# The turn of a fused expert, projection and coefficient stage, put in another order

## The diff under test

- TensorE releases the key and query products (kq) after each of their three banks, ScalarE squares and VectorE reduces each bank by itself, and the root of the norms follows at once.
- The rates are computed half by half in bank 2 instead of banks 0 and 1. ScalarE copies them out, and applies the sigmoid to the copy at the start of the next turn.
- The turn, values and rates of p are ordered anew on TensorE: keys turned, then values, then the turned xn, then the queries turned.
- The last two groups of key dots of a batch are summed and taken a turn later (the new batch `done`), and its coefficients are stored at the head of SP's turn.
- The expert's input xg is normalised, and its bias added, a turn ahead; for the first batch this stands before the turns, and ahead of GpSimd's wait for the stored zeros.
- The products have four slots instead of three, each of 675 columns; `wo` and `b_wide` lie in the space of xn.

```diff
@@ -797,19 +797,18 @@
         w_kq = m.sbuf("w_kq", [128, 2 * D])
         w_v = m.sbuf("w_v", [128, D])
         w_b = m.sbuf("w_b", [128, D])
-        wo = m.sbuf("wo", [128, D])
         ln_cols = m.sbuf("ln_cols", [128, 2])
-        b_wide = m.sbuf("b_wide", [128, TT])
         bwo = m.sbuf("bwo", [128, D])
         var = m.sbuf("var", [128, NTILES])
         tmp = m.sbuf("tmp", [128, NTILES])
         shift = m.sbuf("shift", [128, NTILES])
         xn = m.sbuf("xn", [128, NT, D])
+        wo, b_wide = xn[:, 0, :], xn[:, 1, 0:TT]
         xnT = m.sbuf("xnT", [128, L])
         norm = m.sbuf("norm", [128, NT * 2 * H])
         kqn = m.sbuf("kqn", [128, NT, 2 * D])
         beta = m.sbuf("beta", [128, 2, L])
-        products = m.sbuf("products", [128, 3, L])
+        products = m.sbuf("products", [128, PRODUCTS, NCH * (C - 1)])
 
         inv = m.sbuf("inv", [128, NCH, 2, SUB, SUB])
         out = [m.sbuf(f"out{u}", [128, NCH, NCOEF]) for u in range(2)]
...
@@ -853,8 +852,13 @@
 
         def iterations(body):
 
-            for i in range(-1, B + 1):
-                body(i + 1 if i + 1 < B else None, i if 0 <= i < B else None, i - 1 if i >= 1 else None)
+            def batch(b):
+                return b if 0 <= b < B else None
+            for i in range(-1, B + 2):
+                body(batch(i + 1), batch(i), batch(i - 1), batch(i - 2))
+
+        def product_slot(b, d):
+            return (ND * b + d - 1) % PRODUCTS
 
         with nc.Block() as block:
             @block.sync
...
@@ -876,7 +880,13 @@
                     sp.dma_start(b_sel[:, b, :], io["moe0_be"][bass.ds(e, 1), :].broadcast_to([128, D])
                                  ).then_inc(b_picked[b], 16)
 
-                def body(e, p, k):
+                def body(e, p, k, done):
+                    if done is not None:
+                        sp.wait_ge(s["out_ready"], done + 1)
+                        sp.wait_ge(s["dots_free"], DOTS + NG * (done + 1))
+                        sp.dma_start(coef_dram[done], out[done % 2][:]).then_inc(s["stored"], 16)
+                        sp.wait_ge(s["stored"], 16 * (done + 1))
+                        sp.sem_inc(s["out_free"], 1)
                     if p is not None:
                         sp.wait_ge(s["kqn_ready"], p + 1)
                         sp.dma_start(k_rows_dram[p].rearrange("(t p) d -> p t d", p=TT), kqn[0:TT, :, 0:D]
@@ -887,12 +897,6 @@
                             sp.dma_start(k_turned_dram[w, p % 2, :, :, p // 2, :],
                                          k_rows_dram[p, :, 32 * w:32 * w + 32].rearrange("(c t) k -> t c k", t=C)
                                          ).then_inc(s["turned"], 16)
-                    if k is not None:
-                        sp.wait_ge(s["out_ready"], k + 1)
-                        sp.wait_ge(s["dots_free"], DOTS + NG * (k + 1))
-                        sp.dma_start(coef_dram[k], out[k % 2][:]).then_inc(s["stored"], 16)
-                        sp.wait_ge(s["stored"], 16 * (k + 1))
-                        sp.sem_inc(s["out_free"], 1)
                 iterations(body)
                 sp.wait_ge(s["turned"], 16 * 4 * B)
 
...
@@ -928,29 +932,29 @@
                                             ).then_inc(s["biased"], 1)
 
                 def product(b, d):
-                    if d > 3:
-                        pool.wait_ge(s["dots_psum"], NG * b + LAST[d - 3] + 1)
+                    if d > PRODUCTS:
+                        pool.wait_ge(s["dots_psum"], NG * b + LAST[d - PRODUCTS] + 1)
                     elif b > 0:
-                        pool.wait_ge(s["dots_psum"], NG * (b - 1) + LAST[ND + d - 3] + 1)
+                        pool.wait_ge(s["dots_psum"], NG * (b - 1) + LAST[ND + d - PRODUCTS] + 1)
                     width = C - d
                     keys = k_all[:, b, :].rearrange("p (c t) -> p c t", t=C)
-                    nc.gpsimd.tensor_tensor(products[:, d % 3, 0:NCH * width].rearrange("p (c t) -> p c t", t=width),
+                    nc.gpsimd.tensor_tensor(products[:, product_slot(b, d), 0:NCH * width].rearrange("p (c t) -> p c t", t=width),
                                             keys[:, :, d:C], keys[:, :, 0:width], ALU.mult).then_inc(s["products_ready"], 1)
 
-                def body(e, p, k):
-                    if e is not None:
-                        add_bias(e)
+                def body(e, p, k, done):
                     if k is not None:
-                        for d in range(4, C):
+                        for d in range(3, C):
                             product(k, d)
                     if e is not None and e + 1 < B:
                         weigh(e + 1)
+                        add_bias(e + 1)
                     if p is not None:
                         add_later_bias(p)
                         pool.wait_ge(s["k_taken"], 2 * (p + 1))
-                        for d in range(1, 4):
+                        for d in range(1, 3):
                             product(p, d)
                 weigh(0)
+                add_bias(0)
                 pool.wait_ge(zeros_stored, 2 * 16 * ZERO_PARTS)
                 pool.wait_ge(out_made, 2)
                 pool.sem_inc(s["zeroed"], 1)
...
@@ -987,7 +991,7 @@
                         if first == 0:
                             pe.wait_ge(s["products_ready"], ND * b + d)
                         pe.wait_ge(s["dots_free"], NG * b + n + 1)
-                        nc.tensor.matmul(dots(n), block_sum[:], products[:, d % 3, first * width:last * width],
+                        nc.tensor.matmul(dots(n), block_sum[:], products[:, product_slot(b, d), first * width:last * width],
                                          start=True, stop=True).then_inc(s["dots_psum"], 1)
 
                 def turned(bank, source, sem):
@@ -996,15 +1000,18 @@
                                                  ident[0:TT, 0:TT])
                     mm.then_inc(s[sem], 1)
 
-                def body(e, p, k):
+                def body(e, p, k, done):
                     if p is not None:
                         pe.wait_ge(s["xnT_ready"], 2 * (p + 1))
                         for t in range(NT):
+                            if t == 4:
+                                pe.wait_ge(s["b_copied"], 2 * p)
                             mm = nc.tensor.matmul(psum[t // 2][0:TT, (t % 2) * 2 * D:(t % 2 + 1) * 2 * D],
                                                   xnT[:, t * TT:(t + 1) * TT], w_kq[:], start=True, stop=True)
-                        mm.then_inc(s["kq_psum"], 1)
-                    if k is not None:
-                        key_dots(k, 0, 3)
+                            if t % 2 == 1:
+                                mm.then_inc(s["kq_psum"], 1)
+                    if done is not None:
+                        key_dots(done, 10, 12)
                     if e is not None:
                         pe.wait_ge(s["xg_ready"], NT * (e + 1))
                         if e >= 2:
@@ -1013,7 +1020,7 @@
                             pe.wait_ge(s["y_taken"], 1)
                         turned(3, xg, "xgT_psum")
                     if k is not None:
-                        key_dots(k, 3, 5)
+                        key_dots(k, 0, 3)
                     if e is not None:
                         pe.wait_ge(s["xgT_ready"], 2 * (e + 1))
                         pe.wait_ge(s["w_gated"], e + 1)
@@ -1022,33 +1029,37 @@
                                                   xgT[:, t * TT:(t + 1) * TT], w_sel[:, e, :], start=True, stop=True)
                         mm.then_inc(s["y_psum"], 1)
                     if k is not None:
-                        key_dots(k, 5, 7)
+                        key_dots(k, 3, 5)
                     if p is not None:
+                        pe.wait_ge(s["kqn_ready"], p + 1)
+                        rates(p, 0)
                         if e is not None:
                             pe.wait_ge(s["y_taken"], e + 1)
                         else:
                             pe.wait_ge(s["q_taken"], 2 * p)
+                        turned(3, kqn[:, :, 0:D], "k_psum")
+                    if k is not None:
+                        key_dots(k, 5, 7)
+                    if p is not None:
+                        pe.wait_ge(s["k_taken"], 2 * (p + 1))
                         for half, (lo, hi) in enumerate(HALVES):
                             mm = nc.tensor.matmul(psum[3 + half][:, 0:hi - lo], w_v[:], xnT[:, lo:hi], start=True, stop=True)
                         mm.then_inc(s["v_psum"], 1)
+                        rates(p, 1)
                     if k is not None:
                         key_dots(k, 7, 10)
-                    if p is not None:
-                        pe.wait_ge(s["kqn_ready"], p + 1)
-                        pe.wait_ge(s["v_taken"], 2 * (p + 1))
-                        turned(3, kqn[:, :, 0:D], "k_psum")
-                        for half, (lo, hi) in enumerate(HALVES):
```

(118 more changed lines are left out.)

## The computation

```python
# expert block: one expert for each sequence
scores = softmax(mean(x, axis=1) @ Wg + bg)
idx = argmax(scores); gate = scores[idx]
h = h + gate * (x @ We[idx] + be[idx])          # x = layernorm(h)
# delta rule, with x = layernorm(h) of the new h
q, k, v = heads(x @ Wq), heads(x @ Wk), heads(x @ Wv)     # 8 heads of 16
beta = sigmoid(heads(x @ Wb))
q, k = q / norm(q), k / norm(k)
# for each row t: S += k_t (beta_t * (v_t - k_t S)); o_t = q_t S
```

## The kernel as it stood

| what | value |
|---|---|
| median of 3 runs | 1784.03 us (1777.97 to 1786.07) |
| the profiled execution, its own time | 1782.3 us |
| its span in the trace | 1780.4 us |
| busy share of the span | TensorE 73%, ScalarE 57%, VectorE 54%, weight loads 49%, GpSimd 26% |
| granted clock of TensorE, mean | 0.745 |

### One profiled run, no edit

The page is one execution under the profiler, slowest core; times in us unless marked ns, Lnnn a source line. Parts: engine busy times, 40 slices in busy tenths (PEclk is TensorE's granted clock), DMA queues, the critical chain, the costliest instruction groups (busy, mean ns, idle before and its releaser), DMA issues. The chain is left out here.

```text
span 1780.4 us, 51239 instructions
## 1 busy us (share of the span) xinstructions
PE 1296.2 (73%) x16378; PEld 881.0 (49%) x16378; DVE 969.6 (54%) x4240; ACT 1016.2 (57%) x2816; POOL 456.9 (26%) x536
## 2 busy tenths in 40 slices
PE   7655399999999747767735666667788722999990
PEld 4344234444444534445424555555555511999990
DVE  1378523333333315888857999995677750333333
ACT  1134299999999325666525777775323211777860
POOL 0013200000000313555510111111065571555550
PEclk9866589999999757888755555555655555999995
DMA  3011533233331271333342333330011116766737
GB/s 82 5 52 68 131 42 53 52 52 52 52 52 26 74 274 31 143 108 147 124 154 73 93 94 93 93 93 10 3 37 31 30 41 215 218 211 205 211 119 212
DMA packets 151675, 171.45 MB, mean 96 GB/s; under 512 B 44295, under 2 KB 128413, under 8 KB 149662
## 3 DMA queue, kind: packets, MB, share of 16 engines
q1 hardware_dynamic: 131846, 137.56, 28.9%
q0 software_dynamic: 13504, 26.54, 4.6%
q10 hardware_dynamic: 6232, 6.14, 1.3%
HBM read 105.26 MB, written 69.60 MB: 98 GB/s over the span
## 5 line engine op out<-in xcount | busy, mean ns | idle before, releaser
L653 ACT ACTIVATE att_e<-tower_banks,att_guard 125x750 f32<-125x750 f32 x384 | 336.8, 882 | 29.8 <-PE tower_banks L568 27.3
L568 PE MATMUL tower_banks<-att_piece_b,att_piece_a 96*125 96x375 bf16 x768 | 207.4, 353 | 19.9 <-issue 8.2
L1438 PE MATMUL tower_banks<-delta_u_rows,delta_k_rows 26*32 26x64 f32 x2400 | 131.2, 306 | 93.4 <-DVE delta_u_rows L1562 81.6
L568 PEld LDWEIGHTS tower_banks<-att_piece_b,att_piece_a 96*125 96x125 bf16 x768 | 75.3, 137 | 176.9 <-ACT att_e L653 167.4
L2150 POOL DMA_INDIRECT result_rows<-experts_y,experts_index x128 | 127.8, 999 | 133.1 <-DVE experts_y L2273 103.6
L582 PE MATMUL tower_banks<-att_e,att_values 125*32 125x375 f32 x1536 | 161.5, 492 | 0.0
L1488 ACT ACTIVATE delta_state<-tower_banks,delta_masks 128x32 f32<-128x32 f32 x596 | 138.3, 283 | 20.0 <-PE tower_banks L1438 4.7
L1682 POOL DMA_INDIRECT slot_rows<-finish_rows,finish_slot_in x96 | 114.6, 1193 | 135.8 <-ACT finish_rows L1899 105.0
L1428 PE MATMUL tower_banks<-delta_keys,delta_state 32*32 32x10 f32 x4800 | 126.1, 205 | 14.1 <-issue 11.4
L2228 ACT ACTIVATE experts_inner<-tower_banks,routing_b 128x240 f32<-128x240 f32 x256 | 105.1, 462 | 45.0 <-PE tower_banks L2183 45.0
L2183 PE MATMUL tower_banks<-experts_xT,experts_w_chunks 128*128 128x240 f32 x512 | 116.2, 371 | 15.5 <-issue 14.8
(11 more groups left out here) (280 smaller groups left out, 2735.7 us busy)
## 6 DMA issues: line engine op xcount, KB each, us to landing
routing_w<-moe_w SPq DMA_DIRECT2D x128, 256.0 KB
chunk_coefficients<-fused_out SPq DMA_DIRECT2D x8, 2812.5 KB, 8.3
delta_coef<-chunk_coefficients SPq DMA_DIRECT2D x25, 900.0 KB, 4.9
head_pieces<-heads_pieces SPq DMA_DIRECT2D x8, 1125.0 KB, 5.2
att_piece_a<-head_pieces SPq DMA_DIRECT2D x96, 93.8 KB
att_piece_b<-head_pieces SPq DMA_DIRECT2D x96, 93.8 KB
slot_rows<-fused_out POOLq DMA_DIRECT2D x6, 1290.0 KB, 12.6
experts_x<-slot_rows SPq DMA_DIRECT2D x64, 120.9 KB
```

The costliest lines, as they stand in the source:

```text
L568: mm = nc.tensor.matmul(psum[2 * (q % 2) + half][0:TT, 0:HALF], piece_a[:, g, q, j * TT:(j + 1) * TT], piece_b[:, g, q, half * HALF:(half ...
L653: nc.scalar.activation(e[0:TT, s % EBUFS, q, :].rearrange("p (a t) -> p a t", a=2), psum_banks[0:TT, 2 * (q % 2):2 * (q % 2) + 2, 0:HALF], ...
L1438: mm = nc.tensor.matmul(state_bank(q)[32 * w:32 * w + 32, :], k_rows[rows, half, u, q, :], u_rows[rows, u, q, 0:64], start=False, stop=Fal ...
```

## A guess before measuring

VectorE's busy time was taken to bound the fused stage's turn. Six turns of 3.0 us (18 us) plus 5.5 us at the start made 23.5 us, with 1.5 us left for new waits: 1762 us, range 1751 to 1776.

## On the chip

About level: a run takes 0.34% more time than it did.

The changed kernel took 1788.13 us (median of 16 runs, 1782.9 to 1793.82) against 1782.53 us for the kernel before in the same series: the ratio is 1.0034, 95% interval 1.0023 to 1.0045. It is slower by a third of a per cent, and the forecast was 1762. The profiled execution has a span of 1785.0 us against 1780.4.

The account below looks back on a forecast made before the run.

Parts of the forecast that it names:

- VectorE sets the floor of a turn: Fused stage, steady turn of 29.30 us: VectorE is busy longest, 24.17 us, against TensorE's 21.93 and ScalarE's 18.50.
- The wait for the first key dots goes: Fused stage: VectorE's idle wait for the first summed key products, about 3 us in each of six turns, should fit behind the inverses.
- GpSimd's work that fell into the gap will fall on busy time: Fused stage: not all the gap is gained, as GpSimd slows VectorE; five products took 4.67 us beside it, 2.98 without.
- a turn of 26.3 us, 6 turns of 3.0: Fused stage: the turn falls from 29.30 to about 26.3 us, and six turns of 3.0 us give 18 us.
- the 5.1 us above the floor of 24.2: Steady turn: time left above VectorE's busy 24.17 us, said to be mainly its wait for the first key products.
- 1.5 us had been left in the whole kernel: Allowance for new waits, 1.5 us, set against the summed gain of 23.5 us.
- The start gives 5.5 us: Stage start: without GpSimd's wait for the stored zeros, the bias that the first residual needs comes 5.5 us earlier.
- The strongest way to the other side: VectorE waits 3 us longer per turn for that chain: six turns lose 18 us, time 1796 us; slower given 0.06.

## Afterwards

### Why the prediction was wrong

**The main cause.** The change made the steady turn of the fused stage (the time in which it goes one batch further) longer, 30.3 us against 28.6, because more of GpSimd's work came to lie under VectorE's inverses, the products in SBUF from which the coefficients are made, and under the coefficients themselves. The same VectorE instructions take longer there: a product of 128x600 elements took 2.33 us beside GpSimd's adding of the next expert's bias and 0.82 without GpSimd, and VectorE's busy time rose from 24.1 to 26.9 us a turn. With only GpSimd's work for the next expert (scaling its weights and bias, and adding the bias) moved to its pauses between the products, and all else of the change kept, VectorE's busy time fell to 24.9 us, the turn to 28.2, and the kernel took 1771.57 us against 1788.13: the 0.34% loss became a gain of 0.41%.

What each part of GpSimd's work costs was not measured by itself. Before the change the scaling lay under the inverses already; the adding of the bias lay mostly in a wait of VectorE, and the product of keys four rows apart came behind that wait. An estimate can be made from the turn behind the five compared, in which no further expert is due. The inverses and coefficients take 13.0 us there against 14.8 in the changed kernel, and 12.2 against 12.6 in the kernel before (sums over the groups of the same instructions, of one turn against the mean of five). So the work for the next expert costs some 1.8 us a turn after and 0.4 before, and the change brought 1.4 of it. Of the 2.8 us the other 0.8 in the inverses and coefficients, and 0.6 in two small instructions on the means, would then come from the new place of GpSimd's products of keys.

Point by point:

- *VectorE sets the floor of a turn.* Right. The changed turn is VectorE's busy time of 26.9 us, 2.1 us of waits for the key dots, and 1.3 us of short gaps.
- *The wait for the first key dots goes, since the path from the scalars to the first sums fits behind the inverses.* Half right. The projection of keys and queries did move there, and the rates no longer hold up the turned input. But the wait only fell from 3.0 to 2.1 us a turn. The dots of the new batch share three banks with the last two dots of the old one, and ScalarE empties those only behind the root of the norms, which needs VectorE's reductions, which come after its inverses: ScalarE stands 5.2 us for them in each turn. So the path did not end behind the inverses; it began again after them. With only the last dots taken ahead of the root in the changed kernel, the wait fell to 0.9 us, the turn by 1.0 us and the time to 1781.85 us.
- *GpSimd's work that fell into the gap will fall on busy time; a turn of 26.3 us, 6 turns of 3.0.* This is the step that failed. The mechanism was named, and it was priced far too low: of the 5.1 us above the floor of 24.2, 2.1 were left for this work, the waits and the gaps together. Measured above the 24.1 us of before were 2.8 us of longer VectorE instructions, 2.1 us of waits for the dots, for which 1.5 us had been left in the whole kernel, and the short gaps of 1.3 us, which stayed. Since the turn before had a mean of 28.6 and not 29.3 us, there was less to gain, too. Even with GpSimd's work moved the turn took 28.2 us, and of the 10.3 us that this kernel gains on the one before, the earlier start, worth 6.8 us alone, is the larger part.
- *The start gives 5.5 us.* Right in kind, and small by a little. With the first bias alone moved ahead of GpSimd's wait for the stored zeros, the kernel before took 1775.06 us, 6.8 us less. In the changed kernel the second batch's bias runs beside the first scalars, and the first projection starts only 4.6 us earlier.
- *The strongest way to the other side: VectorE waits 3 us longer for the chain of keys, values and rates.* This did not happen; VectorE waited less than before. The forecast named a slower time, then, but not the way to it: the loss came as longer instructions, which the table of waits does not show.

The sum of after, by the trace: the first reciprocal of the norms comes 6.6 us earlier, from there to the last coefficients it takes 239.5 us instead of 228.7, and the stage ends 4.2 us later; the span is 4.6 us longer. Of the 10.8 us between 228.7 and 239.5 the five turns make 8.5. The first turn is 1.6 us shorter, and the end of the stage, from the seventh reciprocal on, 3.9 us longer: a term that the forecast did not have.

The Trainium skill, SBUF — State Buffer, section "Who interferes with whom", says that a VectorE instruction with two inputs in SBUF contends with a GpSimd instruction that reads SBUF, and calls the ports that the two share an exclusive lock. The trace agrees: the 2.33 us instruction ended 0.69 us after the bias, near the 0.82 us that it takes without it. By the same section an instruction with at most one input in SBUF and no 2-port mode is not held up, and here the residual, which adds from PSUM, took 1.00 us beside the bias (in the kernel with GpSimd's work moved) and 1.02 us after it.

### What to carry to other kernels

When a wait is taken away, look at what ran on the other engines during it: work of GpSimd that cost little beside an idle VectorE was paid almost in full beside VectorE's products of two inputs in SBUF (a bias of 1.80 us by itself made the instruction beside it 1.5 us longer), and it appeared as longer instructions, not as a wait. Compare the mean time of instructions of the same shape before and after, and look at the timeline of both for what ran beside them: part of the work that looked guilty here, the scaling, had lain there all along. Put GpSimd's work beside stretches in which VectorE reads PSUM. When a stage is deferred to the next turn, follow its buffers too: the two deferred groups of sums were small, but they held the ring on which the next batch's first sums depended.

### What the runs showed that had not been expected

The blocking also hits the smallest instructions. Of the scalars' instructions on 125x6 elements, one took 528 ns instead of 171 in the mean of five turns, beside a product of GpSimd, and one took 1.65 us at the start, 0.17 us elsewhere, beside the second batch's bias. Each of them ended within 0.05 us of the end of the GpSimd instruction beside it.
